# Edge slots inverted by rank and macro, with weighted bytes in two sums

### Which function is being tuned?

```python
def _L0_gnn_ref(node_feat, edge_feat, senders, receivers, W1, b1, W2, b2):
    N_NODES = 50000
    in_agg = jax.ops.segment_sum(edge_feat, receivers, num_segments=N_NODES)
    out_agg = jax.ops.segment_sum(edge_feat, senders, num_segments=N_NODES)
    upd_in = jnp.concatenate([in_agg, out_agg, node_feat], axis=1)
    hcat = jax.nn.relu(upd_in @ W1 + b1)
    return hcat @ W2 + b2
x = _layernorm(x + _L0_gnn_ref(x, edge_attr_64, src, dst, W1, b1, W2, b2), axis=-1)
```

### What does the change do?

The hot row of a slot becomes one of the rank alone (128 wide in place of 384). The macro's hot row is made twice, once weighted with 1, 256 or 65,536 (by the edge's third) times the tile's number, once with that weight times the partition's number plus 1, so that two sums per tile, with the same stationary operand, hold the three thirds of a macro as three bytes each; VectorE takes the bytes apart and makes `slot_row` of them. ScalarE makes 4 of 7 chunks of the first kind and 3 of 7 of the second, VectorE the others. All hot rows of the ranks have room of their own, with no reuse of buffers. The mates of an edge come from DRAM shifted by one tile at a partition each, with -1 past the last of a group of 32, so that the masking by `behind` goes. The lookups are done for each quadrant of 32 edges by itself: 4 matmuls of 3 columns for a tile, in place of one of 12. The picking of window starts moves ahead of the inversion. The first two pairs take their hot rows in parts, the receivers' of both first, and their matmuls for pair 1 stay as they were.

```diff
-ROWS_BY_ACT = 4 * HOT_TILES
+CHUNK = 14
+BYTE = 256
+TILES_BY_ACT = 4
+PARTS_BY_ACT = 3
+BEFORE = 14
 BETWEEN = 9
-AHEAD = 40
-NEXT = 4
-CHUNK = 14
-CHUNKS = ET // CHUNK
-SLOTS = THIRDS * P
-SLOT_BUFFERS = 3
-ACTS = 2
-ORDER = [c in (4, 11) for c in range(CHUNKS)]
-FIRST_BITS = 1024
+AHEAD = 16
+ORDER = [4, 5, 6, 3, 0, 1, 2]
...
+            sp.wait_ge(rows_made, 1)
+            sp.dma_start(macro_flat[:].rearrange("(p t) -> p t", p=P), macro_16[:, 1, :]).then_inc(rows_kept, 16)
             sp.wait_ge(rows_made, 2)
-            sp.dma_start(macro_flat[:].rearrange("(p t) -> p t", p=P), macro_16[:, 2, :]).then_inc(rows_kept, 16)
-            sp.dma_start(bin_flat[:].rearrange("(p t) -> p t", p=P), bin_16[:, 0, :]).then_inc(rows_kept, 16)
-            sp.wait_ge(rows_kept, 32)
             for q in range(QUADS):
-                part = slice(q * QUAD_EDGES, (q + 1) * QUAD_EDGES)
-                sp.dma_start(mate_bins[q * 32:(q + 1) * 32].rearrange("p s j r -> p (s j r)"), bin_flat[part].rearrange("(o e) -> o e", o=1).to_broadcast([32, QUAD_EDGES])).then_inc(mates_in, 16)
+                sp.dma_start(mate_flat[q, 0:32, :], bin_16[q * 32:(q + 1) * 32]).then_inc(rows_kept, 16)
+            sp.wait_ge(rows_kept, 16 + QUADS * 16)
+            sp.wait_ge(nobody_kept, QUADS * 16)
+            for q in range(QUADS):
+                behind = bass.AP(mate_flat, (q * 2 * 32 + 1) * ET, [[ET, 32], [1, 32 * ET]])
+                sp.dma_start(same[q * 32:(q + 1) * 32].rearrange("p j t -> p (j t)"), behind).then_inc(mates_in, 16)
...
+            def hots(made, values, width, first=0):
                 tiles = made.shape[1]
                 return nc.vector.tensor_tensor(
-                    made, count2[:, 0:width, :].unsqueeze(1).to_broadcast([P, tiles, width, 2]),
+                    made, count2[:, first:first + width, :].unsqueeze(1).to_broadcast([P, tiles, width, 2]),
                     values.unsqueeze(2).to_broadcast([P, tiles, width, 2]), ALU.is_equal)
             def by_two(values):
                 return values.rearrange("p (s r) -> p s r", r=2)
+            def chunk(values, c, size=HOT_TILES):
+                return values[:, c * size // 2:(c + 1) * size // 2]
+            def macro_hots(c):
+                hots(chunk(macro_hot, c), chunk(by_two(macro_16[:, 0]), c), MACROS).then_inc(macro_hot_made, 1)
+            def weighed(out, c, values):
+                return nc.vector.tensor_tensor(out, chunk(macro_hot, c), chunk(by_two(values), c).unsqueeze(2).to_broadcast([P, HOT_TILES // 2, MACROS, 2]), ALU.mult)
...
+            nc.vector.tensor_tensor(by_tile[:], weight[:, 0], tile_count[:], ALU.mult).then_inc(weights_made, 1)
+            nc.vector.tensor_scalar(by_part[:], weight[:, 0], part_1[:, 0:1], None, ALU.mult).then_inc(weights_made, 1)
+            for c in range(1, HOT_CHUNKS):
+                macro_hots(c)
+            hots(third_hot[:], by_two(third[:]), THIRDS).then_inc(group_chain, 1)
...
-            nc.vector.tensor_tensor(picked[:], picked[:], code_hot[:], ALU.mult).then_inc(rank_chain, 1)
-            dve.wait_ge(rank_chain, 1)
-            nc.vector.tensor_tensor(picked[:, :, 0:6, :], picked[:, :, 0:6, :], picked[:, :, 6:12, :], ALU.add).then_inc(rank_chain, 1)
-            dve.wait_ge(rank_chain, 2)
-            nc.vector.tensor_tensor(picked[:, :, 0:3, :], picked[:, :, 0:3, :], picked[:, :, 3:6, :], ALU.add).then_inc(rank_chain, 1)
-            dve.wait_ge(group_chain, 8)
-            dve.wait_ge(rank_chain, 3)
-            nc.vector.tensor_tensor(slot[:], picked[:, :, 0, :], slot_base[:], ALU.add).then_inc(rank_chain, 1)
-            nc.vector.tensor_tensor(picked[:, :, 1, :], picked[:, :, 1, :], picked[:, :, 2, :], ALU.add).then_inc(rank_chain, 1)
-            dve.wait_ge(rank_chain, 5)
-            nc.vector.tensor_tensor(slot[:], slot[:], picked[:, :, 1, :], ALU.add).then_inc(rank_chain, 1)
-            dve.wait_ge(rank_chain, 6)
-            for n, c in enumerate(c for c in range(CHUNKS) if ORDER[c]):
-                made = nc.vector.tensor_copy(slot_acts[:, n * CHUNK:(n + 1) * CHUNK], slot[:].rearrange("p s r -> p (s r)")[:, c * CHUNK:(c + 1) * CHUNK])
-            made.then_inc(slot_made, 1)
-            dve.wait_ge(slot_counts_made, 1)
-            for n, c in enumerate(c for c in range(CHUNKS) if not ORDER[c]):
-                if n >= SLOT_BUFFERS:
-                    dve.wait_ge(inverted, taken_by(n - SLOT_BUFFERS, False))
-                at = slice(c * CHUNK // 2, (c + 1) * CHUNK // 2)
-                nc.vector.tensor_tensor(
-                    by_slot[n % SLOT_BUFFERS], slot_count[:].unsqueeze(1).to_broadcast([P, CHUNK // 2, SLOTS, 2]),
-                    slot[:, at].unsqueeze(2).to_broadcast([P, CHUNK // 2, SLOTS, 2]), ALU.is_equal).then_inc(by_slot_made, 1)
...
+            nc.vector.tensor_tensor(same, same, bin_16[:].unsqueeze(1).to_broadcast([P, 32, ET]), ALU.is_equal).then_inc(group_chain, 1)
+            for n, half in enumerate((16, 8, 4, 2)):
+                dve.wait_ge(group_chain, n + 2)
+                nc.vector.tensor_tensor(same[:, 0:half], same[:, 0:half], same[:, half:2 * half], ALU.add).then_inc(group_chain, 1)
+            dve.wait_ge(group_chain, 6)
+            nc.vector.tensor_tensor(later[:], same[:, 0], same[:, 1], ALU.add).then_inc(group_chain, 1)
+            dve.wait_ge(counts_kept, len(BANKS))
+            for c in range(THIRDS):
+                run = counts[:, c * QUADS:(c + 1) * QUADS, :].rearrange("p q t -> p (q t)")
+                nc.vector.tensor_tensor_scan(upto[:, c * QUADS:(c + 1) * QUADS, :].rearrange("p q t -> p (q t)"), run, run, 0.0, ALU.add, ALU.max).then_inc(upto_made, 1)
+            def edge_hots(q):
+                part = slice(q * QUAD_EDGES, (q + 1) * QUAD_EDGES)
+                dve.wait_ge(macros_in[q], 16)
+                nc.vector.tensor_scalar(edge_macro[0:MACROS, part], edge_macro[0:MACROS, part], part_0[0:MACROS, 0:1], None, ALU.is_equal).then_inc(edge_hot_made, 1)
+            edge_hots(0)
+            edge_hots(1)
+            dve.wait_ge(weights_kept, 2)
+            dve.wait_ge(group_chain, 7)
+            for c in range(TILES_BY_ACT, HOT_CHUNKS):
+                weighed(tile_hot[c], c, by_tile_16[:]).then_inc(tiles_made, 1)
+            edge_hots(2)
             dve.wait_ge(rows_picked, THIRDS)
             for c in range(THIRDS):
             dve.wait_ge(start_chain, THIRDS + 1)
             for c in range(THIRDS):
                 nc.vector.scalar_tensor_tensor(out=start_col[:, c:c + 1], in0=smaller_count[:, c:c + 1], scalar=start_banks[c][0:MACROS, ET:ET + 1], in1=start_banks[c][0:MACROS, ET + 1:ET + 2], op0=ALU.mult, op1=ALU.add).then_inc(start_chain, 1)
-            dve.wait_ge(upto_made, THIRDS)
-            dve.wait_ge(slot_bits_made, 1)
-            nc.vector.tensor_scalar(slot_row[:], slot_bits[:].bitcast(U16), float(1 - FIRST_BITS), 0.0, ALU.add, ALU.max).then_inc(slots_ready, 1)
+            edge_hots(3)
...
+            def parts_of(c):
+                if c < TILES_BY_ACT:
+                    dve.wait_ge(tiles_by_act, c + 1)
+                else:
+                    dve.wait_ge(tiles_made, c - TILES_BY_ACT + 1)
+                weighed(chunk(macro_hot, c), c, by_part_16[:]).then_inc(parts_made, 1)
+            parts_of(ORDER[0])
+            parts_of(ORDER[1])
+            dve.wait_ge(looked_kept, len(BANKS))
+            nc.vector.tensor_tensor(picked[:], picked[:], third_hot[:], ALU.mult).then_inc(rank_chain, 1)
+            dve.wait_ge(rank_chain, 1)
+            nc.vector.tensor_tensor(picked[:, :, 0, :], picked[:, :, 0, :], picked[:, :, 1, :], ALU.add).then_inc(rank_chain, 1)
+            nc.vector.tensor_tensor(picked[:, :, 2, :], picked[:, :, 2, :], by_two(later[:]), ALU.subtract).then_inc(rank_chain, 1)
+            dve.wait_ge(rank_chain, 3)
+            nc.vector.tensor_tensor(slot[:], picked[:, :, 0, :], picked[:, :, 2, :], ALU.add).then_inc(rank_chain, 1)
+            dve.wait_ge(rank_chain, 4)
+            for n, c in enumerate(ORDER):
+                for half in range(2):
+                    at = c * 2 + half
+                    hots(chunk(by_slot, at, CHUNK), chunk(slot[:], at, CHUNK), P, 1).then_inc(by_slot_made, 1)
+                if 1 <= n and n + 1 < HOT_CHUNKS and ORDER[n + 1] >= PARTS_BY_ACT:
+                    parts_of(ORDER[n + 1])
...
+            nc.vector.tensor_copy(found[:], ps_slots).then_inc(found_made, 1)
+            dve.wait_ge(found_made, 1)
+            for j in range(THIRDS):
+                nc.vector.tensor_scalar(digits[:, :, j, :], found[:], 8 * j, BYTE - 1, ALU.logical_shift_right, ALU.bitwise_and).then_inc(found_made, 1)
+            dve.wait_ge(found_made, THIRDS + 1)
+            nc.vector.scalar_tensor_tensor(out=slot_row[:].rearrange("p (c h) -> p c h", c=THIRDS), in0=digits[:, 1], scalar=float(P), in1=digits[:, 0], op0=ALU.mult, op1=ALU.add).then_inc(slots_ready, 1)
...
+            def weighed(out, c, values, lo, hi):
```

(121 more changed lines are left out.)

224 lines of the change are left out of this document (92 added, 132 removed).

### Where does the old version spend its time?

The page is one execution under the profiler, slowest core; times in us unless marked ns, Lnnn a source line. Parts: engine busy times, 40 slices in busy tenths (PEclk is TensorE's granted clock), DMA queues, the critical chain, the costliest instruction groups (busy, mean ns, idle before and its releaser), DMA issues.

```text
span 555.7 us, 20004 instructions
## 1 busy us (share of the span) xinstructions
PE 484.1 (87%) x7278; PEld 278.2 (50%) x7278; DVE 491.7 (88%) x1750; ACT 364.1 (66%) x795; POOL 333.5 (60%) x314
## 2 busy tenths in 40 slices
PE   2902478867999999999999999999999999999992
PEld 2902477634555545545455555554554555545550
DVE  7995399836999998999999999999999999999992
ACT  2890789002767677666776777667677776677675
POOL 3000000277777787777877777778777877877600
PEclk9999999978999999999999999999999999999997
DMA  4992000033555555655565665566555655655521
GB/s 110 234 210 73 2 1 2 14 61 59 127 143 130 149 131 138 145 126 152 115 154 138 139 144 141 125 155 140 127 140 128 153 142 128 147 137 136 142 90 42
DMA packets 75704, 66.27 MB, mean 119 GB/s; under 512 B 50600, under 2 KB 51624, under 8 KB 75144
## 3 DMA queue, kind: packets, MB, share of 16 engines
q1 hardware_dynamic: 59200, 43.12, 32.1%
q0 software_dynamic: 9408, 9.80, 11.0%
q10 hardware_dynamic: 7056, 12.85, 6.0%
HBM read 52.78 MB, written 12.95 MB: 118 GB/s over the span
## 4 chain that ended last, share of the span: by engine, by line
PE 69%; DVE 12%; DMA 7%; issue 4%; POOL 3%; ACT 2%; SPq 1%; POOLq 0%; DVEq 0%
PE ps_hid L1046 27%; PE ps_hid L1042 15%; PE ps_y L1096 14%; PE ps_agg L1026 12%; DMA room_b<-macro_flat 6%; DVE room_b L627 5%; POOL rows_t L488 3%; DVE mates L678 1%; PE ps_y L1001 1%; DVE room_a L593 1%; ACT room_a L844 1%; DMA rows_t<-rows_tiled_dram,slot_row 1%; DVE stats L745 1%; DVE mates L681 1%; ACT picked L860 1%
## 5 line engine op out<-in xcount | busy, mean ns | idle before, releaser
L488 POOL DMA_INDIRECT rows_t<-rows_tiled_dram,slot_row x294 | 329.1, 1119 | 191.4 <-DVE slot_row L642 102.1
L1046 PE MATMUL ps_hid<-agg,w 64*128 64x512 f32 x784 | 178.6, 595 | 1.4 <-ACT agg L922 0.7
L884 ACT ACTIVATE room_c<-ps_hid,b 128x1024 f32<-128x1024 f32 x98 | 106.9, 1114 | 51.5 <-PE ps_hid L1046 38.8
L903 ACT ACTIVATE y_t<-res,shift,rstd 128x64 f32<-128x64 f32 x392 | 135.3, 433 | 0.9 <-DVE shift L761 0.9
L1046 PEld LDWEIGHTS ps_hid<-agg,w 64*128 64x128 f32 x784 | 76.3, 188 | 93.9 <-issue 91.9
L678 DVE TENSOR_SCALAR mates<-node_order,local 128x176 bf16<-128x176 bf16 x576 | 111.5, 295 | 0.0
L1042 PE MATMUL ps_hid<-x_T,w 64*128 64x512 f32 x392 | 99.0, 624 | 0.0
L1096 PE MATMUL ps_y<-room_c,w 128*32 128x256 f32 x1568 | 93.9, 380 | 0.2 <-ACT room_c L884 0.2
L1026 PE MATMUL ps_agg<-mates,rows_t 128*32 128x168 bf16 (+1 forms) x1176 | 70.8, 245 | 7.3 <-DVE mates L681 4.4
L1026 PE MATMUL ps_agg<-mates 128*32 128x168 bf16 (+1 forms) x2352 | 74.9, 243 | 0.0
L895 ACT ACTIVATE std<-var_d,eps 128x8 f32<-128x8 f32 x49 | 14.7, 301 | 72.9 <-DVE var_d L754 72.9
(11 more groups left out here) (124 smaller groups left out, 389.5 us busy)
## 6 DMA issues: line engine op xcount, KB each, us to landing
x_T<-x_cols_dram SPq DMA_DIRECT2D x49, 256.0 KB
x_t<-x_dram SPq DMA_DIRECT2D x49, 256.0 KB
out_dram<-y_t ACTq DMA_DIRECT2D x49, 256.0 KB
rows_t<-rows_dram SPq DMA_DIRECT2D x294, 32.5 KB
room_b<-macro_flat SPq DMA_DIRECT2D x4, 1200.5 KB
rows_t<-rows_tiled_dram,slot_row POOLq DMA_INDIRECT x294, 2.9
mates<-bin_flat SPq DMA_DIRECT2D x4, 392.0 KB, 6.3
w<-w_dram SPq DMA_DIRECT2D x2, 192.0 KB, 27.9
```

Source lines behind the costliest of these rows:

```text
L488: nc.gpsimd.indirect_dma_start(out=rows_t[m % 3][:, 0, t, :], out_offset=None, in_=rows_tiled[:, :], in_offset=bass.IndirectOffsetOnAxis(a ...
L884: nc.scalar.activation(hid[:, c, :], ps_hid[c][:].rearrange("p a n -> p (a n)"), ACT.Relu, bias=b_1[:, c:c + 1]).then_inc(relu_done, 1)
L903: last = nc.scalar.activation(y_t[b][:, n, :], res[b][:, n, :], ACT.Identity, bias=shift[b][:, n:n + 1], scale=rstd[b][:, n:n + 1])
L1046: mm = nc.tensor.matmul(ps_hid[c][:, a, :], w_1[feats, part, c * P:(c + 1) * P], agg[feats, part, :], start=False, stop=part == 1, skip_gr ...
```

### How fast was the old version?

| | before |
|---|---|
| median time | 558.32 us |
| the profiled execution's time | 557.5 us |
| its span | 555.7 us |
| busy TensorE, VectorE, ScalarE | 484.1, 491.7, 364.1 us |
| start of the first gather | 107.4 us |
| granted TensorE clock, mean | 0.982 |
| TensorE busy from 200 to 300 us | 99.55 of 100 us |
| VectorE busy from 200 to 300 us | 94.73 of 100 us |

### What did the forecast say?

TensorE was taken to bound the inversion and to stay busy with the pairs from 150 us on. Gains of 17 - 1 + 7.5 + 1 = 24.5 us gave 534 us, range 528 to 543.

### Did it help?

Faster: a run takes 3.3% less time than it did.

| | before | after |
|---|---|---|
| median time | 557.66 us | 537.78 us |
| ratio, 95% interval | | 0.967 (0.9624 to 0.9715) |
| the profiled execution's time, its span | 557.5, 555.7 us | 538.09, 536.3 us |
| `slot` ready, first hot row of a slot begins | 68.9 us | 63.0 us |
| `slot_row` done | 106.5 us | 86.5 us |

The medians differ by 19.9 us, and by the ratio of the runs the kernel is faster by 3.3%. One of the four executions of the changed kernel took 594.12 us at a mean granted clock of 0.858, where the others have 0.981 or 0.982, and the ratio leaves it out (the median of the other three is 537.47 us). `slot_row` is done 20.0 us earlier, and the span ends 19.4 us earlier: the gain was made ahead of the first gather and kept. Of the 20.0 us, 5.9 come ahead of `slot` and 14.1 between `slot` and `slot_row` (37.6 us before, 23.5 after).

The account below looks back on a forecast made before the run.

Parts of the forecast that it names:

- Time won ahead of the pairs reaches the end: From 150 us on TensorE is always busy with the unchanged pairs, so time won before them should reach the end.
- 17 us by the inversion, with 392 products at 47 ns: From `slot` to `inverted`: TensorE bounds it with 392 matmuls, 18.6 us; 20 us where it took 37, so 17 us won.
- 1.2 us lost on the bytes: Behind the inversion's products: taking the bytes apart costs about 2 us instead of 0.8, entered as 1 us lost.
- 7.5 us ahead of `slot`, with the last 280 lookups at 27 ns behind edge hots at 50 us: Ahead of the inversion: edge hots done near 50 us, lookups near 58, `slot` near 61 instead of 68.9; 7.5 us won.
- ScalarE's share of the weighted rows just in time, near 79 us: During the inversion: ScalarE's 68 remaining parts at 0.28 us each end near 79 us, just ahead of their use.
- 1 us by pair 1's hots in parts: At the start of the pairs: making the second pair's hot rows in parts gives 1 us more.
- The forecast way to a slower kernel: Products, hot rows and quadrant lookups cost about 27 us more, kernel 562 us; chance of slower by over 1%: 0.01.

### Why was the prediction right, and where a term was off?

Forecast were 534 us, with a range of 528 to 543 and faster by over 1% at 0.95. The kernel took 537.78 us against 557.66, a ratio of 0.967 (0.9624 to 0.9715). The forecast gain was 17 - 1 + 7.5 + 1 = 24.5 us; the traces have 14.7 - 0.7 + 5.9 + 0 = 19.9 us.

**The main cause of the outcome.** The new inversion, with hot rows of 128 columns in place of 384 and two products per tile in place of three, shortened the stretch from `slot` to `slot_row` from 37.6 to 23.5 us. With the old inversion put back alone into the changed kernel, the time was 549.12 us (ratio 0.9893), so 0.022 of the time, some 12.4 us, is the inversion's. The rest, 5.9 us in the trace and 7 us by the times, comes from the work ahead of it, as the net of a gain and a loss.

**Time won ahead of the pairs reaches the end: right.** `slot_row`, the indices for the gathers, came 20.0 us earlier and the end of the span 19.4 us earlier. TensorE stayed busy with the pairs.

**17 us by the inversion, with 392 products at 47 ns: right in mechanism, too large.** TensorE does bound it, as forecast. But from `slot` (each edge's place, ready) to the end of the products it took 22.0 us, not 20, so 14.7 us were won. The rate was taken from the tail of the old inversion. In the new one the first 73 or so products start 81 ns apart, and only from 70.1 us on are they 46 ns apart: 98 columns in 81 ns are the level of 1.2 GHz. Ahead of them TensorE had been busy for 4.99 of 14.3 us (47.0 to 61.3 us) with small lookups and 1.1 us with others, and then idle for 1.9 us. 73 products at 35 ns more are 2.5 us, which is about the miss. The old inversion hid such a start: TensorE waited for VectorE's hot rows for 4.0 us more behind its first product. The granted clock shows nothing of this, as its records begin at 70.0 us in this execution; the spacing of like matmuls is what shows it. The other runs agree: with whole lookups the records begin at 61.0 us and the products start 81 ns apart from 55.2 us to about then; with each whole lookup issued four times they do so from 68.5 to 72.3 us, though TensorE had been busy for 13.60 of 15.00 us ahead (48 to 63 us), with 4.5 us idle between. The Trainium skill, page "TensorE: Matmul & The Clock Gate", section "Wait — 56ns, not 53.3ns?", has start-to-start times of the columns divided by 1.2 GHz while the array is cold. An estimate by it for 98 columns is 82 ns, and the trace agrees with 81 ns.

**1.2 us lost on the bytes: nearly right.** From the end of the products to `slot_row` it took 1.54 us in place of 0.85, 0.7 us lost.

**7.5 us ahead of `slot`, with the last 280 lookups at 27 ns behind edge hots at 50 us: the step that failed.** The forecast was that the last edge hots (hot rows of the edges' macros) would be done at 50 us and the lookups at 58. `slot` was ready at 63.0 us, not 61, for 5.9 us won, and the two parts of the step missed by more, 3.3 us each, in opposite ways. VectorE was done with the edge hots at 46.7 us. The lookups ended at 61.3 us, 14.6 us behind them, since 520 of the 784 were still to do, not 280. It ran them in batches of 128 matmuls with 128 weight loads, each batch in 1.2 us and then idle, with no other engine to wait for, 2.25 us as a rule and 7.39 us once. A batch and its gap together are 3.46 us, or 27 ns for each matmul: this is the rate that the prediction took from the old lookups, so its rate held for another reason than it gave, and its count was wrong. With one lookup of 12 columns per tile, alone, the lookups ended at 48.2 us, `slot` was ready at 54.0 us, 14.9 us earlier than before, and the kernel took 526.0 us (ratio 0.947, 0.9418 to 0.9521), about 11 us less than as changed. So it is luck that this term came as near as 5.9 to 7.5.

What TensorE waited for in the gaps were its instructions. The trace has them as packets of 16 KB, and one packet lies at each gap: it begins when its batch has about ended, 3.4 to 3.6 us after the packet before, takes 0.94 to 1.14 us, and the next batch begins 1.3 to 1.5 us behind it. The counts agree: the queue of kind "instruction" moved 20, 21, 24 and 26 such packets in kernels with 7,082, 7,278, 7,670 and 7,866 matmuls and as many weight loads, so six packets more for 1,568 instructions more, about 260 each. The gap of 7.39 us is one in which the packet began only 4.9 us after its batch had ended; the DMA engines were 96% busy in it. Busy DMA engines alone don't make such a gap: with the old inversion put back, the first gap lasted 2.50 us at 86% busy. What held the packet back stays open. By the Trainium skill, page "Runtime: NRT & Kernel Launch", section "Instruction fetch mechanics", an engine's instructions are refilled in 16 KiB blocks of 256 instructions; the packets and batches of this trace agree with it in size, but the cost at a block's end, "mostly hidden" by that section, was 2.25 us in the open here.

**What was not forecast: the order.** The kernel before did its lookups behind the matmuls for the window starts, and these waited for `row_hot` (a small hot row by which they pick), which VectorE made only behind a multiplication of 4.44 us: the first lookup began at 56.4 us, 4.9 us after that multiplication had ended. Moving just those two small operations in the kernel before gave a ratio of 0.9788 (0.9731 to 0.9845), and `slot_row` 12.9 us earlier. The prediction counted the lookups from the edge hots, so it used the new order without naming it. The order gained 12.9 us of `slot_row` and the small lookups gave 9.0 back; the prediction had neither.

**ScalarE's share of the weighted rows just in time, near 79 us: right.** It ended at 79.8 us (61.43 and 18.33) and TensorE had no gap.

**1 us by pair 1's hots in parts: open.** With pair 1 in one piece the kernel took 538.1 us, ratio 0.9705 (0.964 to 0.9771), which doesn't tell itself from 0.967. The parts brought pair 1 forward by 2.6 us, and in the profiled execution the pairs behind it took 4.0 us longer, in part by waits for gathered rows.

**The forecast way to a slower kernel** asked for half speed of VectorE where float16 and bfloat16 mix, and for 100 ns per small lookup. Neither came: a piece of macro hots takes 1,581 ns with bfloat16 out of float16, against 1,578 with float16 alone, and the small lookups run at 1.2 us for 128, or 9.5 ns each, 27 ns with their gaps.

### What carries over to other kernels?

Splitting a matmul to use fewer columns multiplies instructions; where one takes only tens of ns, count them, as they came here, in batches of 128 with their weight loads at some 3.5 us each, before the split is taken for free. Before a stage is made cheaper, look at what stands ahead of it in each engine's order: two operations of under 1 us together, moved, brought `slot_row` forward by 12.9 us here, nearly as much as the new inversion with its 14.1 us. And a rate read from the tail of a busy stretch isn't that of its head.

### What did the runs show of the hardware?

- TensorE issued matmuls of 98x32 weights and 3 columns, turning through the four quadrants, at 9.5 ns each (128 in 1.21 us), against 28 ns for 98x128 weights and 12 columns (128 in 3.60 us). The Trainium skill, page "TensorE: Matmul & The Clock Gate", section "Wait — 56ns, not 53.3ns?", puts the least start-to-start time near 25 ns; the whole lookups agree, the quadrant lookups went well below it in this trace, and the measurement decides.
- Long runs of such matmuls came in batches of 128 with as many weight loads, one for each 16 KB packet of instructions. In the changed kernel packets began 3.4 to 3.6 us apart, and 3.4 to 4.1 us apart with each whole lookup issued four times, though the quadrant lookups of a batch took only 1.21 us. The gaps behind the quadrant lookups were 2.2 to 2.6 us, and once 7.39 us (6.64 us in the run with the old inversion), where the packet began 4 to 5 us late.
- The records of the granted clock began at 70.0, 61.0 and 72.3 us in three of the executions, and the column shows 1.00 ahead of them. Matmuls of 98 columns started 81 ns apart up to about these times, as at 1.2 GHz, and 46 ns apart behind them. The spacing of like matmuls shows the level where the column doesn't.
